# Attention steps reordered: V behind PV, X reloaded in halves, the division directly behind PV, a first Q/K projection ahead of the scores

**Trace summary.** How to read it: one execution, slowest core, us unless ns; L and a number is a source line. 1 busy time by engine, 2 the same in 40 slices (tenths; PEclk the granted TensorE clock), 3 DMA queues, 4 the chain that set the end, 5 groups by cost and what they waited for, 6 DMA issues and landing times.

```text
span 1470.2 us, 51277 instructions
## 1 busy us (share of the span) xinstructions
PE 1169.6 (80%) x19964; PEld 842.1 (57%) x19964; DVE 916.1 (62%) x2167; ACT 718.7 (49%) x1497; POOL 618.2 (42%) x628
## 2 busy tenths in 40 slices
PE   4578888888888888888888888888888876699996
PEld 2456665666666656665666666666666654545452
DVE  6456666666666666666666666666666665456663
ACT  5444444444444444444444444444444442366764
POOL 3454444444444444444444444444444430303223
PEclk8889999999999999999999999999999987899997
DMA  4765555555555555555555555555555555000000
GB/s 108 198 137 133 132 127 124 129 132 126 122 131 131 132 132 132 132 131 132 123 131 127 131 115 131 121 131 125 132 128 130 121 132 117 17 1 15 7 14 22
DMA packets 117038, 165.06 MB, mean 112 GB/s; under 512 B 43792, under 2 KB 55056, under 8 KB 117008
## 3 DMA queue, kind: packets, MB, share of 16 engines
q1 hardware_dynamic: 117008, 164.67, 48.5%
HBM read 109.80 MB, written 21.23 MB: 89 GB/s over the span
## 4 chain that ended last, share of the span: by engine, by line
PE 54%; DVE 19%; issue 14%; ACT 7%; SPq 2%; DVEq 1%; DMA 1%; POOL 1%; ACTq 0%; POOLq 0%
PE ZB L587 18%; PE SPS L570 9%; DVE PTZ L868 9%; PE SPS L571 7%; PE ZB L595 7%; DVE SSB L927 4%; DVE PTZ L882 3%; ACT PRS L1218 2%; PE ZB L745 2%; ACT V L1223 2%; PE ZB L555 2%; PE SPS L737 1%; SPq L399 1%; PE ZB L729 1%; PE ZB L763 1%
## 5 line engine op out<-in xcount | busy, mean ns | idle before, releaser
L927 DVE CUSTOM_DVE_ANT_0 SSB<-SPS,MASK 128x640 f32<-128x640 f32 (+7 forms) x512 | 378.2, 747 | 433.5 <-PE SPS L571 392.6
L1218 ACT ACTIVATE PRL<-SSB,NM 128x640 f32<-128x640 f32 (+3 forms) x256 | 253.4, 990 | 346.8 <-DVE NM L927 346.8
L570 PE MATMUL SPS<-KHP,QS 128*128 (+2 forms) x768 | 366.7, 478 | 69.7 <-DVE NM L927 59.5
L587 PE MATMUL ZB<-PTZ,VR 32*64 32x256 f32 (+2 forms) x16384 | 341.4, 302 | 70.3 <-ACT V L1223 68.6
L587 PEld LDWEIGHTS ZB<-PTZ,VR 32*64 32x64 f32 x16384 | 270.0, 134 | 127.5 <-issue 103.4
L444 POOL TENSOR_TENSOR X<-X,OT 128x512 f32 (+1 forms) x64 | 81.7, 1277 | 472.6 <-ACT OT L1228 472.6
L571 PE MATMUL SPS<-KLP,QS 128*128 (+2 forms) x768 | 276.2, 367 | 0.0
L570 PEld LDWEIGHTS SPS<-KHP,QS 128*128 128x128 f32 x768 | 154.9, 202 | 197.0 <-issue 115.4
L868 DVE STREAM_TRANSPOSE PTZ<-PRL 128x640 f32<-128x640 f32 (+3 forms) x256 | 258.7, 1029 | 11.6 <-ACT PRL L1218 11.6
L1218 ACT ACTIVATE PRS<-SSB,NM 128x128 f32<-128x128 f32 (+3 forms) x256 | 142.3, 556 | 214.0 <-DVE NM L927 213.8
L595 PE MATMUL ZB<-WO,PTZ 128*128 (+1 forms) x512 | 104.4, 371 | 112.7 <-DVE PTZ L882 112.7
(11 more groups left out here) (158 smaller groups left out, 1004.2 us busy)
## 6 DMA issues: line engine op xcount, KB each, us to landing
VR<-v_scratch SPq DMA_DIRECT2D x256, 256.0 KB, 6.7
XTB<-xt_scratch SPq DMA_DIRECT2D x32, 512.0 KB, 4.6
KHP<-KHP SPq DMA_DIRECT2D x64, 256.0 KB, 6.2
KLP<-KLP SPq DMA_DIRECT2D x64, 256.0 KB, 6.5
v_scratch<-V SPq DMA_DIRECT2D x32, 512.0 KB, 5.4
RSB<-rcp_scratch SPq DMA_DIRECT2D x64, 256.0 KB, 3.9
WQK<-in_W_q SPq DMA_DIRECT2D x33, 64.0 KB, 3.0
WQK<-in_W_k SPq DMA_DIRECT2D x33, 64.0 KB, 2.7
```

Source lines behind the costliest of these rows:

```text
L570: pe.matmul(SP_[n % 2][:, c0:c0 + wc], q, kh[:, c0:c0 + wc], start=True, stop=False)
L587: last = pe.matmul(ZB[h * DH:(h + 1) * DH, i, kt * TR:QT * TR], VR[rows, j, kt, h * DH:(h + 1) * DH], turned_block(h, kt, j, rows), start= ...
L927: v.tensor_tensor_reduce(out=SSB[n % 2][:, 0:w], in0=SP_[n % 2][:, 0:w], in1=MASK[:, S - w:S], scale=1.0, scalar=BIG, op0=ALU.add, op1=ALU ...
L1218: act.activation(exps_of(n), SSB[n % 2][:, 0:w], ACT.Exp, bias=NM[:, col:col + 1], scale=-1.0, accum_out=L[:, col:col + 1]).then_inc(exp_d ...
```

**Timings so far.**

| | us | share of the span |
|---|---|---|
| profiled execution's own time | 1471.97 | |
| span of its trace | 1470.2 | |
| PE busy, matmul | 1169.6 | 80% |
| PE busy, weight load (overlaps) | 842.1 | 57% |
| DVE busy | 916.1 | 62% |
| ACT busy | 718.7 | 49% |
| POOL busy | 618.2 | 42% |

**Reference program.**

```python
x = L0_attn_resid_stream                      # (4, 1024, 128) float32
# attention on layernorm(x); inside, a second layernorm with weight and bias
q = einsum('bsd,hde->bshe', x, W_q) + b_q
k = einsum('bsd,hde->bshe', x, W_k) + b_k
v = einsum('bsd,hde->bshe', x, W_v) + b_v
scores = einsum('bqhe,bkhe->bhqk', q, k) * 64 ** -0.5      # causal mask, then
pattern = softmax(scores, axis=-1)
z = einsum('bhqk,bkhe->bqhe', pattern, v)
x = x + einsum('bqhe,hed->bqd', z, W_o) + b_o
x = x + ffn(layernorm(x))                     # 8 experts, 2 of them per token
```

**Patch.** It moves the V projection of the next step from ahead of PV to behind it (onto ZB banks 2 and 3, once the division has read them), and reloads X in two halves, each as soon as the V projection has read it. The division (`zn`) stands behind mask 12 and two transposes. The Q/K projection 0 of the next step comes ahead of scores 0, and on ACT its eviction comes ahead of the last exponential of the step before, which has moved over the step's border. The V spread is issued in two parts at different places. PE's order of scores among PV blocks is shifted by one or more units.

```diff
+        def stage_x(sp, it, c):
+            part = bass.ds(((it // HP) % B) * S + c * CH, CH)
+            sp.wait_ge(v_filled, it * 2 + c - 1)
+            sp.nop(nofuse=True)
+            sp.dma_start(XTB[:, c * CH:(c + 1) * CH], xt_dram[:, part]).then_inc(x_staged[c], DMA)
...
             if not (isinstance(it, int) and it == 0):
                 sp.wait_ge(qk_evac, it * 4)
-                sp.nop(nofuse=True)
-                sp.wait_ge(v_filled, it * 2)
...
-                sp.dma_start(XTB[:, :], xt_dram[:, bass.ds(b * S, S)]).then_inc(staged, DMA)
...
                     stage(sp, it + 2)
-                    store_v(sp, it + 1, 1 - par)
                     spread(sp, it + 1, 1 - par, 0)
                     spread(sp, it + 1, 1 - par, 1)
-                spread_v(sp, it, half, par)
+                spread_v(sp, it, half, par, 0)
+                if not last:
+                    stage_x(sp, it + 2, 0)
+                    stage_x(sp, it + 2, 1)
+                spread_v(sp, it, half, par, 1)
+                if not last:
+                    store_v(sp, it + 1, 1 - par)
...
             def qk(s):
                 if s == 0:
                     pe.wait_ge(staged, staged_count(it + 1))
+                    pe.wait_ge(x_staged[0], (it + 1) * DMA)
+                    wait(pe, out_copied, it * 2 - 2)
+                if s == 2:
+                    pe.wait_ge(x_staged[1], (it + 1) * DMA)
                     pe.wait_ge(v_evac, it * 2 + 2)
-                    wait(pe, out_copied, it * 2 - 2)
...
             def v_of(s):
-                    pe.wait_ge(qk_evac, it * 4 + 5 + s)
-                    pe_v(pe, it + 1, s)
+                    pe.wait_ge(zn_done, it * 2)
+                pe_v(pe, it + 1, s, ZB[:, 2 + s, :])
...
+            qk(0)
             scores(0)
-            qk(0)
+            qk(1)
             scores(1)
-            qk(1)
-            scores(2)
             qk(2)
-            scores(3)
             qk(3)
-            scores(4)
-            v_of(0)
-            scores(5)
-            v_of(1)
+            scores(2, 3, 4)
             values(0)
-            scores(6)
+            scores(5, 6, 7)
             values(1)
-            scores(7)
+            scores(8, 9)
             values(2)
-            scores(8)
+            scores(10)
             values(3)
-            scores(9)
+            scores(11)
             values(4, 5)
-            scores(10)
+            scores(12)
             values(6, 7)
-            scores(11)
+            scores(13, 14)
+            v_of(0)
             out_of(0)
-            scores(12)
+            v_of(1)
             out_of(1)
-            scores(13, 14, 15)
+            scores(15)
...
             mask(6)
+            mask(7)
             turn(0, 1)
-            mask(7)
+            mask(8)
+            mask(9)
             turn(2, 3)
-            mask(8)
+            mask(10)
             turn(4, 5)
-            mask(9)
+            mask(11)
             turn(6, 7)
-            mask(10)
-            turn(8, 9, 10)
-            mask(11)
+            mask(12)
+            turn(8, 9)
             zn(0)
             zn(1)
-            turn(11)
-            mask(12)
-            mask(13)
+            mask(13)
+            turn(10, 11)
+            mask(14)
             turn(12)
-            mask(14)
             mask(15)
...
+            qk(0)
+            if not first:
+                act_exp(act, it - 1, 1 - par, UNITS - 1)
+            qk(1)
             exps_to(0, 1)
-            qk(0)
-            exps_to(1, 2)
-            qk(1)
-            exps_to(2, 3)
             qk(2)
-            exps_to(3, 4)
+            exps_to(1, 2)
             qk(3)
-            exps_to(4, 5)
-            v_of(0)
-            exps_to(5, 6)
-            v_of(1)
-            exps_to(6, 9)
+            exps_to(2, 9)
...
-            exps_to(11, 12)
+            exps_to(11, 13)
+            v_of(0)
             out_of(0)
-            exps_to(12, 13)
+            exps_to(13, 14)
+            v_of(1)
             out_of(1)
-            exps_to(13, 14)
-            exps_to(14, 16)
+            exps_to(14, 15)
```

More of the change, by code:

```diff
@@ L212, in build_program @@
         staged = sem("staged")
+        x_staged = [sem(f"x_staged{c}") for c in range(2)]
         keys_spread = [sem(f"keys_spread{c}") for c in range(2)]
@@ L276, in staged_count @@
         def staged_count(it):
-            return it * (4 * DMA) + 2 * DMA
+            return it * (3 * DMA) + 2 * DMA
         FFN_LOADS = 27
+        def stage_x(sp, it, c):
[3 more added lines that the diff above has]
+            sp.dma_start(XTB[:, c * CH:(c + 1) * CH], xt_dram[:, part]).then_inc(x_staged[c], DMA)
         def stage(sp, it):
             pair = it % HP
-            b = (it // HP) % B
             if not (isinstance(it, int) and it == 0):
                 sp.wait_ge(qk_evac, it * 4)
-                sp.nop(nofuse=True)
-                sp.wait_ge(v_filled, it * 2)
                 sp.nop(nofuse=True)
@@ L307, in store_v, with spread_v @@
             sp.dma_start(v_dram[par], V[:, :, :].rearrange("p t c -> p (t c)")).then_inc(v_stored[par], DMA)
-        def spread_v(sp, it, half, par):
+        def spread_v(sp, it, half, par, c):
             sp.wait_ge(v_stored[par], (half + 1) * DMA)
             sp.nop(nofuse=True)
-            wait(sp, pv_done, it * QT)
+            if not (isinstance(it, int) and it == 0):
+                sp.wait_ge(pv_done, (it - 1) * QT + (c + 1) * TC)
             src = v_dram[par].rearrange("(j k) (t c) -> k j t c", k=TR, c=P)
-            for tiles, landed in ((slice(0, TC), v_early), (slice(TC, QT), v_late)):
-                for i in range(P // TR):
-                    sp.dma_start(VR[i * TR:(i + 1) * TR, :, tiles, :], src[:, :, tiles, :]).then_inc(landed, DMA)
+            tiles = slice(c * TC, (c + 1) * TC)
+            for i in range(P // TR):
+                sp.dma_start(VR[i * TR:(i + 1) * TR, :, tiles, :], src[:, :, tiles, :]).then_inc((v_early, v_late)[c], DMA)
         def spread_sums(sp, it):
@@ L357, in _ @@
                 spread(sp, 0, 0, c)
+            for c in range(2):
+                stage_x(sp, 1, c)
             for b in range(1, B):
@@ L380, in load_ffn @@
                 sp.wait_ge(staged, staged_count(STEPS))
+                for c in range(2):
+                    sp.wait_ge(x_staged[c], STEPS * DMA)
                 sp.wait_ge(zeroed, 1)
@@ L555, in pe_qk, with pe_v @@
             pe.matmul(bank, WQK[:, h, :], XTB[:, c * CH:(c + 1) * CH], start=True, stop=True).then_inc(qk_filled, 1)
-        def pe_v(pe, it, s):
+        def pe_v(pe, it, s, bank):
             for k in range(TC):
                 t = s * TC + k
-                last = pe.matmul(TB[s][:, k * P:(k + 1) * P], XTB[:, t * P:(t + 1) * P],
+                last = pe.matmul(bank[:, k * P:(k + 1) * P], XTB[:, t * P:(t + 1) * P],
                                  WV[:, bass.ds((it % HP) * 2, 2), :].rearrange("p h e -> p (h e)"), start=True, stop=True)
@@ L601, in pe_bias @@
             pe.wait_ge(wo_loaded, 3 * DMA)
-            pe.wait_ge(v_evac, 4)
+            pe.wait_ge(qk_evac, 8)
             for p in range(HP):
@@ L622, in qk @@
                     pe.wait_ge(staged, staged_count(it + 1))
+                    pe.wait_ge(x_staged[0], (it + 1) * DMA)
+                    wait(pe, out_copied, it * 2 - 2)
+                    if first:
+                        pe.wait_ge(v_evac, 2)
+                if s == 2:
+                    pe.wait_ge(x_staged[1], (it + 1) * DMA)
                     pe.wait_ge(v_evac, it * 2 + 2)
-                    wait(pe, out_copied, it * 2 - 2)
-                if s == 2 and first:
-                    pe.wait_ge(xt_ready, 2 * B)
+                    if first:
+                        pe.wait_ge(xt_ready, 2 * B)
                 pe_qk(pe, it + 1, s, ZB[:, s, :])
             def v_of(s):
-                if not last:
-                    pe.wait_ge(qk_evac, it * 4 + 5 + s)
-                    pe_v(pe, it + 1, s)
+                if last:
+                    return
+                if first:
+                    pe.wait_ge(qk_evac, 8)
+                else:
+                    pe.wait_ge(zn_done, it * 2)
+                pe_v(pe, it + 1, s, ZB[:, 2 + s, :])
             def values(*blocks):
@@ L637, in values @@
                 if blocks[0] == 0:
-                    if not last:
+                    if last:
+                        pe.wait_ge(out_copied, it * 2 - 2)
+                        pe.wait_ge(v_evac, it * 2 + 2)
+                    else:
                         pe.wait_ge(qk_evac, it * 4 + 8)
-                        pe.wait_ge(v_evac, it * 2 + 4)
-                    elif last:
-                        pe.wait_ge(out_copied, it * 2 - 2)
                 pe_values(pe, it - 1, *blocks)
@@ L778, in _ @@
             pe.wait_ge(wv_loaded, DMA)
-            pe_v(pe, 0, 0)
-            pe_v(pe, 0, 1)
+            pe_v(pe, 0, 0, TB[0])
+            pe_v(pe, 0, 1, TB[1])
```

(61 more changed lines are left out.)

**Outcome.** Faster: a run takes 13.7% less time than it did.

The kernel took 1270.98 us, the median of 4 runs (1267.94 to 1273.76), against 1473.61 us before (4 runs, 1471.52 to 1474.94): a ratio of 0.863, with a 95% interval of 0.860 to 0.866. It is also more than the 177 us that the prediction named as the ceiling (5.9 us in each of 30 steps), and more than the whole of the two waits in the earlier trace rows, 181.3 us.

The account below looks back on a forecast made before the run. TensorE sets the pace during PV, its two waits capping the gain at about 177 us. Minus 3.3 and 2.3, plus 2 and 1, net about 2.7 us a step, 30 times: 81 us, so 1392 us, 8 in 10 between 1358 and 1432.

Parts of the forecast that it names:

- the ceiling: TensorE's waits before the output projection and before PV, together 5.9 us a step, about 177 us at most to gain.
- the two places of waiting: TensorE stands still before the output projection (3.6 us a step) and before PV (2.3 us a step).
- The wait for the division: Before the output projection: two transposes ahead of the division, scores 13 and 14 meanwhile; wait nearly vanishes, minus 3.3 us a step.
- The wait ahead of PV: Before PV: moving V saves 2.3 us a step; ScalarE's run of evictions and exponentials gives back about 2 us.
- Masks pacing the scores: Three scores in a row before each of the first two PV blocks wait for masks: about 1 us more a step.
- the second step that failed: Whole loop step: only TensorE's two waits, 5.9 us, could be gained; no term for its busy time.
- The reload of X: After V's first half: X's load, 4.6 us to land, just fits beside about 4.6 us of other work.
- The feared late landing: Half of X lands up to 8 us after issue, holding Q/K projection 0: step 0.3 us longer, 1483 us; slower: 0.05.

**Why the prediction was wrong.**

**The main cause.** The direction and the two places of waiting were right; the kernel gained 202.6 us where 81 were forecast, because two terms of the sum failed: masks were forecast to cost time and gave some back, and the slow clock behind TensorE's idle time was not in the sum at all. The main cause of the gain is that the division comes soon behind PV, so that TensorE no longer stands still ahead of the output projection and no longer runs the work behind it at half clock. With that part alone put into the kernel before, and scores 12 moved ahead of the output projection, it took 1366.5 instead of 1474.3 us, 107.8 us less. The second is the new order of scores and masks: the kernel after with the division late and V ahead of PV still took 1381.7 us, 92.6 us less than before. (That kernel also keeps X in halves, the split V spread and the Q/K order; the last, undone in the kernel after, gave 1269.2 us and so no difference.) The third is V behind PV, 22 us: with V ahead the kernel took 1292.7 us. Scores first, the three are 93, 89 and 22 us, together the whole; division first, they are 108, 74 and 22. So the division's part is the largest if it is taken first, and about as large as that of the scores if it is taken second.

**The wait for the division.** Forecast to shrink by 3.3 us a step; it went from 3.35 to 0.72 us, by 2.6. The mechanism held: two transposes (of units 8 and 9, 1.57 us) stand ahead of the division instead of three and a mask. Of the 0.7 us that is left, 0.5 come from the work put beside it: the scores of units 13 and 14, estimated at 2.5 us, took 2.0 (748.16 to 750.17 us).

**The wait ahead of PV, a cost taken twice too high and put on one engine.** Forecast: 2.3 us go with V, and 2 us come back, because ScalarE has a long run of evictions and exponentials to do before PV may start. The wait went from 2.22 to 1.06 us, so 1.2 us were gained where 0.3 were forecast. PV does wait for the last Q/K eviction, in 16 of 18 steps, but ScalarE does not work up to it: in every second step it stands idle for 0.8 us ahead of this eviction, waiting for GpSimd's split of Q, and for 0.45 us in the others. With the first Q/K eviction put one exponential later, the kernel took 1269.2 us against 1271.0, so the order within ScalarE's run did not set PV's start.

**Masks pacing the scores, the first step that failed.** The prediction added 1 us a step, since three scores in a row now stand ahead of each of the first two PV blocks. TensorE's waits for masks fell instead, from 1.68 to 0.81 us a step. The new cost itself is there and near the forecast: all of the 0.81 us stands ahead of the third scores of these two groups (0.33 and 0.56 us in the step from 731.91 us on). What went are the old waits at the end of a step and the start of the next, 0.40, 1.07 and 0.21 us ahead of scores 15, 0 and 5 in the step from 726.05 us on; these stretches now hold fewer scores, and the scores that moved between PV blocks have a PV block of 1.4 to 2 us in which their masks are done. Only the new cost was counted, not the old one that went.

**The clock, the second step that failed.** The prediction took the two waits, 5.9 us a step, for the ceiling of the gain. TensorE's busy time fell too, from 30.29 to 28.22 us a step, a term that the sum had at nothing. Before, the clock fell to half around each stretch of 3.35 us without work and in every fourth step also in the wait for V, 5.2 us a step on average; the mean in the loop was 0.93 and is 0.99 now. With that stretch filled with twelve useless matmuls in the kernel before, a step in which the clock stayed up took 35.41 us instead of 37.55 us on average, and the kernel 1440.8 instead of 1474.6 us. With the division late again in the kernel after, it took 1406.4 us: 2.7 us more of waiting cost 4.2 us a step. The rows for this were in the trace before: the output projection at 744.17 us took 1.15 us for eight matmuls, and the next at 746.60 us took 1.91 us for the same eight. The Trainium skill, page "TensorE: Matmul & The Clock Gate", section "HAM oscillation — how this bites in real kernels", describes this pattern, a wait (there for a transfer) in every round of a loop that puts the engine back to its low clock each time; the trace before agrees, with 0.50 at 746 to 748 us and a fall around the wait in each of 28 steps.

**The reload of X.** Forecast to just fit. A half landed 2.9 us after its issue, and TensorE waited for it 0.7 us in 18 steps. The feared late landing did not come.

In sum, a step was forecast to lose 2.7 us (the terms as written, 3.3 + 2.3 - 2 - 1, give 2.6) and lost 6.47: 4.40 of waiting (3.35 to 0.72, 2.22 to 1.06, 1.68 to 0.81, less 0.26 of new waits) and 2.07 of busy time, nearly all of it the slow clock. What is not settled is how the 92.6 us divide among the order of scores, the halves of X and the split V spread. In that kernel the waits for masks fell by 1.3 us a step, the wait ahead of PV by 0.7 and the busy time by 1.2; this points at the scores and the clock, but the three parts were not run apart.

**What to carry to other kernels.**

An idle stretch of TensorE is worth more than its length where the granted clock falls behind it: look at the same matmuls right behind the stretch and later, in several steps and not in one, and price both. When work is moved under a stretch in which the bottleneck is hardly ever short of work, subtract what that work waited for at its old place as well as adding what it waits for at the new one. And price parts in the order in which they stack: the same place of the division was worth 89 us in one surrounding and 135 in another.

**What the runs showed of the hardware that was not expected.**

The clock's fall has no fixed place against the idle stretch that brings it. In the kernel before, the same wait of 3.35 us came in every step. Once the granted clock was still 1.00 from 744 to 745 us, with TensorE at work from 744.17 us on, and 0.50 from 746 to 747 us; once it was 0.50 already from 179 to 180 us, with TensorE idle until 180.63 us. The fall that begins inside the stretch costs part of its time where nobody works: of 6.8 us at half clock, some 2 us were idle. In the kernel after with the division late again, the same wait of 3.48 us went with a full clock in 5 of 28 steps (1.00 from 661 to 669 us) and with a slow one in the others (0.50 from 735 to 737 us, two steps later and so in the same code on the same buffers). The Trainium skill, page "TensorE: Matmul & The Clock Gate", section "What's actually happening", says that the gate's window runs free of the program and does not restart with it. The steps agree with that, since the program and its wait are the same in them, but no run here moved the one against the other.

Shorter idle pieces brought the clock down too. In the kernel with the filled stretch it fell 23 times in 28 steps behind waits of about 2 us and of 1.08 us (0.50 from 668 to 671 us), so that filling one stretch did not keep it up everywhere. In the kernel after, it still fell in 4 of 28 steps, each time behind PV's start and a wait of 1.35 us (0.50 from 701 to 703 us).
